# Local attention per head on 64 rows of TensorE, in two row groups with a PSUM bank each

**Profile.** How to read it: one execution, slowest core, us unless ns; L and a number is a source line. 1 busy time by engine, 2 the same in 40 slices (tenths; PEclk the granted TensorE clock), 3 DMA queues, 4 the chain that set the end, 5 groups by cost and what they waited for, 6 DMA issues and landing times.

```text
span 4917.1 us, 121241 instructions
## 1 busy us (share of the span) xinstructions
PE 4393.3 (89%) x45816; PEld 2881.8 (59%) x45816; DVE 3225.4 (66%) x4082; ACT 2540.4 (52%) x3366; POOL 2186.2 (44%) x2368
## 2 busy tenths in 40 slices
PE   6997788788799988999889998899978999799997
PEld 4663233444477745777357773577736777367773
DVE  4762233666688846888368874788737887378874
ACT  2113443322466645666456664566645666456664
POOL 1340000333666615666056660566606665066650
PEclk9998899999899999999999999999999999999999
DMA  2000000000222212322122230222202322022220
GB/s 85 0 0 0 0 0 0 0 0 0 57 72 73 68 35 51 74 68 71 33 57 68 72 73 26 57 72 73 69 26 59 74 68 73 26 61 68 73 72 17
DMA packets 141769, 230.38 MB, mean 47 GB/s; under 512 B 35696, under 2 KB 38512, under 8 KB 140528
## 3 DMA queue, kind: packets, MB, share of 16 engines
q1 hardware_dynamic: 141680, 229.03, 18.3%
HBM read 25.48 MB, written 2.10 MB: 6 GB/s over the span
## 4 chain that ended last, share of the span: by engine, by line
PE 75%; ACT 7%; DVE 7%; issue 6%; POOL 3%; SPq 1%; DMA 0%; DVEq 0%; POOLq 0%; ACTq 0%; PEldq 0%
PE PS L929 19%; PE PS L949 13%; PE PS L1018 7%; PE PS L1009 7%; PE PS L455 4%; PE PS L996 3%; PE PS L1307 2%; PE PS L991 2%; PE PS L993 2%; PE PS L981 2%; PE PS L1297 1%; POOL Qbd L555 1%; ACT gl L1315 1%; PE PS L465 1%; PE PS L778 1%
## 5 line engine op out<-in xcount | busy, mean ns | idle before, releaser
L1126 DVE TENSOR_TENSOR m<-PS,ropel 128x1024 f32<-128x1024 f32 x768 | 904.4, 1220 | 489.1 <-ACT sqk L1029 319.0
L929 PE MATMUL PS<-Wqkv,xt 128*128 128x512 f32 x2304 | 1111.6, 606 | 124.2 <-POOL xt L1168 76.2
L1175 POOL TENSOR_TENSOR m<-m 128x512 f32<-128x512 f32 x384 | 493.1, 1284 | 794.3 <-DVE m L1126 794.3
L1182 POOL TENSOR_TENSOR m<-m,rqk 128x1024 f32<-128x1024 f32 x384 | 722.8, 1903 | 102.6 <-ACT rqk L1075 102.6
L929 PEld LDWEIGHTS PS<-Wqkv,xt 128*128 128x128 f32 x2304 | 402.3, 195 | 430.2 <-issue 334.3
L1176 POOL TENSOR_TENSOR m<-m 128x512 f32<-128x512 f32 x384 | 490.9, 1278 | 0.0
L949 PEld LDWEIGHTS PS<-ident,m 128*128 128x128 f32 x3072 | 361.8, 142 | 217.7 <-issue 196.2
L1116 DVE TENSOR_REDUCE ss<-sqk 128x16 f32<-128x1024 f32 x384 | 448.4, 1209 | 0.0
L555 POOL TENSOR_SCALAR Qbd<-qf,hmask 128x128 f32<-128x128 f32 x512 | 245.5, 498 | 452.9 <-ACT qf L524 251.0
L949 PE MATMUL PS<-ident,m 128*128 128x128 f32 x3072 | 403.5, 275 | 12.1 <-POOL m L1182 12.1
L1018 PE MATMUL PS<-OTs,Wo 128*128 128x128 f32 x3072 | 399.1, 284 | 6.7 <-ACT OTs L1057 6.7
(11 more groups left out here) (219 smaller groups left out, 8021.2 us busy)
## 6 DMA issues: line engine op xcount, KB each, us to landing
Vbd<-vst SPq DMA_DIRECT2D x1152, 128.0 KB, 2.4
Vbd<-vst SPq DMA_DIRECT2D x768, 64.0 KB, 2.0
Wqkv<-in_Wqkv SPq DMA_DIRECT2D x6, 1536.0 KB, 6.6
Wo<-in_Wo SPq DMA_DIRECT2D x6, 512.0 KB, 6.6
X<-in_xT SPq DMA_DIRECT2D x1, 2048.0 KB, 10.3
out_xT<-X SPq DMA_DIRECT2D x8, 256.0 KB, 2.1
W<-in_W SPq DMA_DIRECT2D x6, 341.0 KB, 3.0
W<-in_W SPq DMA_DIRECT2D x6, 192.0 KB, 2.8
```

The source lines that it names most:

```text
L929: mm = pe.matmul(PS[:, bank + j, :], x, Wqkv[:, c0:c0 + GW], start=True, stop=True)
L1126: ins = dve.tensor_tensor(heads(product[:, k, :], DH), heads(two_banks((BQ, BK)[k]), DH), table, ALU.mult)
L1175: pool.tensor_tensor(r[:, :, 0:mid], r[:, :, 0:mid], w[:, :, mid:DH], ALU.add)
L1182: pool.tensor_tensor(r, r, rqk[:, half, k * HEADS:(k + 1) * HEADS].unsqueeze(2).broadcast_to([P, HEADS, DH]), ALU.mult).then_inc((t_rotq, ...
```

**Old kernel.**

| | before |
|---|---|
| time, median of 3 (lowest to highest) | 4,918.98 us (4,917.99 to 4,924.0) |
| profiled execution: its time, its span | 4,918.9 us, 4,917.1 us |
| TensorE matmuls busy | 4,393.3 us (89%), 45,816 records |
| TensorE weight loads busy | 2,881.8 us (59%) |
| VectorE, ScalarE, GpSimd busy | 66%, 52%, 44% |
| chain of waits | TensorE 75%, ScalarE 7%, VectorE 7%, issue 6% |

**Task.**

```python
# 16 heads of 64, windows of 32 queries, each sees its own 32 keys and the 32 before
bk2, bv2 = (look(bk), look(bv))                  # the window before and the window: 64 keys
sim = jnp.einsum('bhwie,bhwje->bhwij', bq, bk2) * QK_SCALE
sim = jnp.where(mask, -jnp.finfo(sim.dtype).max, sim)
attn = jax.nn.softmax(sim, -1)
out = jnp.einsum('bhwij,bhwje->bhwie', attn, bv2)
...
for i in range(DEPTH):                           # DEPTH = 6
    x = attn_layer(shift_tokens(x), Wqkv[i], q_scale[i], k_scale[i], Wo[i]) + x
    x = ffn_layer(shift_tokens(x), ln_g[i], ln_b[i], W1[i], b1[i], W2[i], b2[i]) + x
```

**Change tried.** The zero halves of the key and value buffers are gone. Each head's score or value product is a matmul of its own on 64 rows, the two heads of a pair on rows 0 to 63 and 64 to 127; the even heads write one PSUM bank and the odd heads the other. The keys' copy to SBUF is one ScalarE operation in place of two. The two VectorE operations that read these banks now go over them in the new order of heads, and the waits of the scores stand ahead of the mask's matmuls.

```diff
@@ -977,37 +977,39 @@
             first = (i % TPB + TPB - 1) // TPB
             first = first if isinstance(i, int) else pe.snap(first)
             pe.wait_ge(t_pTc, n - 1 + 2)
+            pe.wait_ge(t_qTc, n + 2)
+            pe.wait_ge(t_kTc, n + 2)
             for j in range(2):
                 pe.matmul(PS[:, BS + j, :], identh[:, :], wmask[:, ds(first, 1), :], start=True, stop=False,
                           skip_group_check=True)
-            pe.wait_ge(t_qTc, n + 2)
-            pe.wait_ge(t_kTc, n + 2)
             for p in range(PAIRS):
-                bank, c0 = BS + p // 4, (p % 4) * P
                 for w in range(NWIN):
-                    q = qT[:, p, WIN * w:WIN * (w + 1)]
-                    if w == 0:
-                        o = PS[0:WIN, bank, c0:c0 + P].rearrange("p (h k) -> p h k", k=KEYS)
-                        pe.matmul(o[:, :, 0:WIN], q, kbd[:, 1 - half, p, :, P - WIN:P], start=False, stop=False,
-                                  skip_group_check=True)
-                        pe.matmul(o[:, :, WIN:KEYS], q, kbd[:, half, p, :, 0:WIN], start=False, stop=False,
-                                  skip_group_check=True)
-                    else:
-                        mm = pe.matmul(PS[WIN * w:WIN * (w + 1), bank, c0:c0 + P], q,
-                                       kbd[:, half, p, :, WIN * (w - 1):WIN * (w + 1)],
-                                       start=False, stop=(p % 4 == 3), skip_group_check=True)
+                    for hd in range(2):
+                        r, c0 = slice(DH * hd, DH * (hd + 1)), p * KEYS
+                        q = qT[r, p, WIN * w:WIN * (w + 1)]
+                        if w == 0:
+                            pe.matmul(PS[0:WIN, BS + hd, c0:c0 + WIN], q, kT[r, 1 - half, p, P - WIN:P],
+                                      start=False, stop=False, skip_group_check=True)
+                            pe.matmul(PS[0:WIN, BS + hd, c0 + WIN:c0 + KEYS], q, kT[r, half, p, 0:WIN],
+                                      start=False, stop=False, skip_group_check=True)
+                        else:
+                            mm = pe.matmul(PS[WIN * w:WIN * (w + 1), BS + hd, c0:c0 + KEYS], q,
+                                           kT[r, half, p, WIN * (w - 1):WIN * (w + 1)],
+                                           start=False, stop=(p == PAIRS - 1), skip_group_check=True)
             mm.then_inc(t_s, 1)
 
         def pv_pe(pe, i, n, newer):
 
             pe.wait_ge(t_pTc, n + 2)
-            pe.wait_ge(t_place, PLACED * (n + 1) + 1)
             if newer:
                 pe.wait_ge(t_vs, n + 1 + 2)
+            wait_apart(pe, t_place, PLACED * (n + 1) + 1)
             for p in range(PAIRS):
                 for w in range(NWIN):
-                    mm = pe.matmul(PS[WIN * w:WIN * (w + 1), BO + p // 4, (p % 4) * P:(p % 4 + 1) * P],
-                                   pT[:, p, WIN * w:WIN * (w + 1)], Vbd[:, w, :, p, :], start=True, stop=True)
+                    for hd in range(2):
+                        r = slice(KEYS * hd, KEYS * (hd + 1))
+                        mm = pe.matmul(PS[WIN * w:WIN * (w + 1), BO + hd, p * DH:(p + 1) * DH],
+                                       pT[r, p, WIN * w:WIN * (w + 1)], Vp[r, w, p, :], start=True, stop=True)
             mm.then_inc(t_o, 1)
 
         def wo_pe(pe, i, n, newer):
@@ -1036,10 +1038,7 @@
         def kTc_act(act, i, n, half):
             act.wait_ge(t_kT, n + 2)
             act.wait_ge(t_s, n - 1 + 2)
-            act.activation(kbd[0:DH, half, :, 0, :],
-                           PS[0:DH, BKT:BKT + 2, :].rearrange("p b (c t) -> p (b c) t", t=P), ACT.Copy)
-            act.activation(kbd[DH:2 * DH, half, :, 1, :],
-                           PS[DH:2 * DH, BKT:BKT + 2, :].rearrange("p b (c t) -> p (b c) t", t=P), ACT.Copy).then_inc(t_kTc, 1)
+            act.activation(kT[:, half, :, :].rearrange("p c t -> p (c t)"), two_banks(BKT), ACT.Copy).then_inc(t_kTc, 1)
 
         def qTc_act(act, i, n):
             act.wait_ge(t_qT, n + 2)
@@ -1081,12 +1080,12 @@
             wait_apart(sp, t_o, n + 1)
             for hd in range(2):
                 cols, q0 = slice(hd * GW, (hd + 1) * GW), KEYS * hd
-                sp.dma_start(Vbd[q0:q0 + WIN, 0, hd, :, :].rearrange("p c d -> p (c d)"),
+                sp.dma_start(Vp[q0:q0 + WIN, 0, :, :].rearrange("p c d -> p (c d)"),
                              vst[P - WIN:P, 1 - half, cols]).then_inc(t_place, 16)
-                sp.dma_start(Vbd[q0 + WIN:q0 + KEYS, 0, hd, :, :].rearrange("p c d -> p (c d)"),
+                sp.dma_start(Vp[q0 + WIN:q0 + KEYS, 0, :, :].rearrange("p c d -> p (c d)"),
                              vst[0:WIN, half, cols]).then_inc(t_place, 16)
                 for w in range(1, NWIN):
-                    sp.dma_start(Vbd[q0:q0 + KEYS, w, hd, :, :].rearrange("p c d -> p (c d)"),
+                    sp.dma_start(Vp[q0:q0 + KEYS, w, :, :].rearrange("p c d -> p (c d)"),
                                  vst[WIN * (w - 1):WIN * (w + 1), half, cols]).then_inc(t_place, 16)
 
         def place_tiles_sp(sp, l):
@@ -1134,8 +1133,10 @@
             dve.wait_ge(t_max, n + 2)
             dve.wait_ge(t_pT, n - 1 + 2)
             dve.wait_ge(t_sum, n - 1 + 2)
-            dve.tensor_tensor(heads(ssub[:, :], KEYS), heads(two_banks(BS), KEYS),
-                              smax[:, :].unsqueeze(2).broadcast_to([P, HEADS, KEYS]), ALU.subtract).then_inc(t_sub, 1)
+            dve.tensor_tensor(ssub[:, :].rearrange("p (c h k) -> p h c k", h=2, k=KEYS),
+                              PS[:, BS:BS + 2, :].rearrange("p h (c k) -> p h c k", k=KEYS),
+                              smax[:, :].rearrange("p (h c) -> p h c", h=2).unsqueeze(3).broadcast_to([P, 2, PAIRS, KEYS]),
+                              ALU.subtract).then_inc(t_sub, 1)
 
         def sum_dve(dve, i, n):
 
@@ -1151,8 +1152,10 @@
             dve.wait_ge(t_orec, n + 2)
             dve.wait_ge(t_oT, n - 1 + 2)
             dve.wait_ge(t_o, n + 2)
-            dve.tensor_tensor(heads(On[:, :], DH), heads(two_banks(BO), DH),
-                              orec[:, :].unsqueeze(2).broadcast_to([P, HEADS, DH]), ALU.mult).then_inc(t_on, 1)
+            dve.tensor_tensor(On[:, :].rearrange("p (c h d) -> p h c d", h=2, d=DH),
+                              PS[:, BO:BO + 2, :].rearrange("p h (c d) -> p h c d", d=DH),
+                              orec[:, :].rearrange("p (c h) -> p h c", h=2).unsqueeze(3).broadcast_to([P, 2, PAIRS, DH]),
+                              ALU.mult).then_inc(t_on, 1)
 
         def resid_dve(dve, i, n):
             dve.wait_ge(t_y, n + 2)
```

More of the change, by code:

```diff
@@ L175, in build @@
         identh = sb("identh", [P, P], BF16, scope=late)
-        kbd = sb("kbd", [P, 2, PAIRS, 2, P], scope=late)
-        Vbd = sb("Vbd", [P, NWIN, 2, PAIRS, DH], scope=late)
+        kT = sb("kT", [P, 2, PAIRS, P], scope=late)
+        Vp = sb("Vp", [P, NWIN, PAIRS, DH], scope=late)
         tiny = sb("tiny", [P, 2], scope=late)
@@ L1547, in _ @@
             end_phase(pool, PH_WO1)
-            pool.memset(kbd[:, :, :, :, :], 0.0)
-            pool.memset(Vbd[:, :, :, :, :], 0.0)
+            pool.memset(kT[:, :, :, :], 0.0)
             pool.memset(vst[:, :, :], 0.0)
```

**Forecast.** The prediction took TensorE to bound the attention stages, with VectorE next: 1.47 us saved less 0.2 given back is 1.27 us a tile, times 192 tiles 244 us, hence about 4,680 us, range 4,610 to 4,790.

**After the run.** Change in run time: +0.29%.

The changed kernel takes 4,934.13 us (median of 7, 4,925.53 to 4,940.32) against 4,919.0 us of the kernel before (7 runs, 4,917.99 to 4,924.0): 1.0029 times the time before, 95% interval 1.0017 to 1.004. It is slower by 0.3%, where 4.9% faster was predicted. The profiled execution is the fastest of the seven, 4,925.53 us with a span of 4,923.7 us; the other 8.6 us of the median are in no trace.

A forecast was written before the change was run, and what follows sets the result against it.

The forecast's parts named there:

- TensorE bounds the attention stages: Six attention stages: the chain of waits is TensorE's matmuls alone, tiles 14.75 us apart, scores 1.90 and value products 1.78.
- the 0.2 us that the prediction gave back to it: Per tile: VectorE comes next as the limit and takes about 0.2 us of the 1.47 us saving.
- its own cycle: VectorE per tile: 12.05 us busy plus partly hidden waits for ScalarE's exponential and square, near 13.2 to 13.4 us.
- Both row groups overlap, and both steps halve, less a fifth for twice the starts: 1.47 us a tile: Scores and value products: 3.68 us become 1.84 with two heads side by side; extra starts and loads leave 1.47 saved.
- its strongest way to slower: Scores and value products: no overlap, 288 records at some 26 ns, 707 us more, about 5,625 us; slower by over 0.2%: 0.08.
- The sum is 192 times the settled tile: All attention tiles: a saving of 1.27 us each, times 192 tiles, gives 244 us.
- One key copy less counts nothing: ScalarE: one of two key copies removed, 1.0 us of a tile, counted as nothing because it was not last to end.
- The two strided VectorE operations cost the same: VectorE: the two strided operations keep their element counts, so no change in time was counted.

**Why the prediction was wrong.**

It predicted 4,680 us and the kernel takes 4,934 us. The main cause: the gain inside the loop, 76.3 us over the six stages, was eaten by 82.8 us lost at the start and the end of the stages, where TensorE meets code that isn't there yet and waited for it 42 times, 71.8 us in all. The sum didn't have this at all; and the gain itself, 0.49 us a tile where 1.27 were predicted, was little more than a third. Even without the waits 192 tiles would have gained only some 94 us, where 244 were predicted.

- *TensorE bounds the attention stages.* Right, and it stayed so: the chain of a settled tile is made of its matmuls alone, 14.75 us before and 14.26 us after. VectorE never came to bound, so the 0.2 us that the prediction gave back to it did not arise; whether its own cycle is 13.2 to 13.4 us stays open, since no tile became so short.
- *Both row groups overlap, and both steps halve, less a fifth for twice the starts: 1.47 us a tile.* This step failed in size. Scores went from 1.90 to 1.72 us and value products from 1.78 to 1.47, 0.49 us in all. The groups do overlap: one column group took four times 27.9 ns, or 112 ns, for a value product of 128 columns, so the same work in halves without overlap of row groups could not have taken less than the old 1.78 us, and it took 1.47. But 128 records in 1.47 us are 11.5 ns each, and with the columns halved once more they still took 10.0 ns each, the scores 10.4. (The run with fewer columns leaves out half of the keys and half of the value columns.) A record with its load has a price of its own of some 10 ns, which the old form (28 ns a value product) hid and the new form (7 ns of columns, 28 halved for the columns and halved for the second group) lays bare. The prediction's sum amounts to 7.7 ns for each of the 288 records (3.68 less 1.47 us), and its strongest way to slower, row groups that don't overlap, to 26 ns; 11.1 ns were measured. So the kernel did not come out slower in the way that the prediction had allowed for.
- *The sum is 192 times the settled tile.* This is the step that turned the sign. The prediction put the cost of more code at nothing, without a reason. The change makes TensorE's instructions 70% more (350 records of matmuls a tile in place of 206), and each stage has eight steps written out one by one, four ahead of a loop of two steps and four behind it, and the loop's first pass. There TensorE stood still 42 times for 71.8 us in all, with nothing in the profile that it waited for, 30 times before value products and 12 times before output products. Every one of these waits ended 1.2 to 1.6 us behind the end of a packet on the instruction queue. Then TensorE ran on at a lower clock (mean 0.79 in 8 us behind two such gaps), which adds to the loss. With the new form in the loop alone (and the step ahead of it) the kernel took 4,905.3 us, with it in the rest of the straight code alone 4,950.1 us, against 4,919.7 us before; the two differences make +16.0 us, and the full change had +15.1. With the same number and shape of matmuls issued from half of the code, by inner loops that repeat two pairs of heads and leave four out, the loss in a stage's third to fifth tile fell from between 9.2 and 13.4 us to between 0.4 and 0.9 us, and the packets on the instruction queue from 118 to 80. Its tiles were 1.51 us slower, which may hide a part of a wait; together with the packets' times it still shows that waiting for code is the cause.
- *One key copy less counts nothing.* Right: settled tiles are 14.26 us apart with one copy and with two.
- *The two strided VectorE operations cost the same.* Right: the subtraction took 1,225 ns before and after, the multiplication 1,218 and 1,215 ns.

The Trainium skill, page "Runtime: NRT & Kernel Launch", section "Instruction fetch mechanics", states that code comes in blocks of 16 KiB, 256 instructions, the next being fetched while one runs, and that this stays hidden behind the pace of issue. The packets here are of 16,384 bytes, and an estimate by the page's figure agrees with their number: the scores grow by 160 instructions and the value products by 128, each at six places of a stage (four in straight code, two in the loop), which makes 1,728, or 6.8 blocks, and 42 packets more in six stages are 7. That it stays hidden doesn't hold here: 256 instructions, half loads and half matmuls, are gone in 1.4 us at 11 ns a record with its load, and packets that follow each other closely start 3.0 to 4.0 us apart.

The Trainium skill, page "TensorE: Matmul & The Clock Gate", section "Part 3: Packing small matmuls — row/col tiling", reckons about 4 ns for each further tile that runs side by side with another. By that, the 128 value products would be bound by columns, at 7 ns each: an estimate of near 0.9 us; the measured 10 to 11.5 ns a record, with a weight load for each, decide against it for this form.

**What to carry to other kernels.**

Multiply a gain per step only by the steps whose code is already there; count the code that a change adds for one engine in straight stretches and in a loop's first pass, above all where short instructions stand densely, and look for "issue" waits in the middle of runs of matmuls. Splitting matmuls to use idle rows pays in full only while the columns of each cost more than the record itself. Here a record costs about 10 ns with its load, so a float32 product of 64 columns, with eight of them side by side (two row groups by four column groups, 7 ns each), is already past the point: its time fell from 1.78 to 1.47 us instead of 0.9. Both are cheap to test: halve the columns with the same number of instructions, and put the same instructions into a loop.

**What the runs showed of the hardware.**

- On the instruction queue, packets of 16 KB that follow each other closely start mostly 3.3 to 4.0 us apart, 3.0 us at the least, each taking some 1 us; TensorE, where it waited, went on 1.2 to 1.6 us behind the end of one (all 42 waits). A loop of two tiles with 700 records and as many loads is not fetched again once passed (no packet from 2620 to 2900 us), but it is in the next stage (19 packets from one stage's start to the next's), though an outer loop runs the same code.
- A wait for code of some 2 us costs more than itself: the output product behind two such gaps took 2.72 us and, in the kernel with the new form in the loop alone, up to 3.61 us, instead of 1.98; the mean granted clock of 2566 to 2570 us, where the latter lies, was 0.57.
- Two inner hardware loops on TensorE, of three turns each between dense matmuls, made a tile 1.51 us longer, about 0.25 us a turn if all of it is theirs. The chain shows 0.04 to 0.14 us of a turn as issue; that the rest is overlap lost at each turn is a guess that no run tests.
